# Silu of the gates as h (1 + tanh h), split over ScalarE, VectorE and GpSimd

## The chip, the cores and the metric

The kernel runs on all 8 cores of one Trainium2 chip. Each core takes two of the 16 sequences of the batch and computes them alone; there is no exchange between cores. The metric is the device time of the slowest core, in microseconds (us). Engines: PE is TensorE (PEld its weight loads), ACT is ScalarE, DVE is VectorE, POOL is GpSimd, SP is SyncE, which issues the transfers.

## The reference, cut to what matters

`xn` is the layer norm of `x`; attention with 16 heads of 16 channels runs on it, and a ternary feed-forward net beside it gives one gate for each output channel.

```python
def _ternary_linear(x, w):            # w_q is w rounded to -1, 0, 1
    rms = jnp.sqrt(jnp.sum(x * x, axis=-1, keepdims=True)) / jnp.sqrt(d)
    return jnp.einsum('bsd,fd->bsf', x / (rms + EPS), w_q)

def _ffn(x, w_up, w_down):
    h = jax.nn.gelu(_ternary_linear(x, w_up), approximate=False)
    return _ternary_linear(h, w_down)

s = _attn(xn, ...)                    # softmax(q k / scale) v, then Wo
g = _silu(_ffn(xn, w_up, w_down))     # silu(z) = z / (1 + exp(-z))
return x + s * g
```

## The kernel before

Each core has B = 2 sequences of 1024 tokens. The program has two stages with a barrier of all engines between them (and a third, for inputs out of range, that doesn't run here).

**Stage 1, `project`** (about the first 168 us), runs over N = 4 blocks m of 512 tokens. For each block it makes q, k and v, and the feed-forward net in KF = 8 slices f: `up(m, f)` on PE into one of the two HIDDEN banks of PSUM, `hidden(m, f)` on ACT (Gelu in place at L761, the square at L776 or L770, the upper half in f16 at L780), `lower_hidden(m, f)` on DVE (L897, the lower half), and `down(m, f)` on PE (L574), which adds 8 slices up in the two DOWN banks, 5 and 6. The sum of squares of the hidden values (`sum_of_squares`, L586) gives the token's factor: DVE reads it (`ms_mean`, L950), POOL makes `ms_r` in three steps (`gate_scale`, L1092, L1094, L1099).

`gates(m)` (L750) on ACT reads the DOWN banks in four pieces of 128x256, times the token's factor, and writes the tensor `gate` (`gate_s` in the trace) for that block. It stands one block late: gates(m-1) runs in block m between hidden(m, 3) and hidden(m, 4). It frees the DOWN banks: `down(m, 0)` on PE waits for the semaphore `rd["down"]`, which each of its four pieces raises by one. For the blocks 0 to 2 it only copies (Identity). At the end of stage 1 ACT loads the table for Silu (`want_table`, L683), applies Silu in place to the three blocks (L756), waits for the last factor, runs gates(3) with Silu straight from PSUM, and loads the table for Exp. Each order is written out by hand: `slots` on ACT and POOL, `first_slots`, `second_slots` and `last_slots` on PE and DVE. The last block has `last_slots` in place of `second_slots`, with the products of sampled queries and keys (`sampled`, L168) and their maxima on DVE (L175) among the slices.

DVE also adds up squares (`sq_sum`, L905, two operands in SBUF; in odd blocks the sum lies in a part of `gate_s`), reads the values into `v_ones` (L943), and reads the angle products (`with_angles`, L918), which for block n waits for the stores of q and k of the blocks before. POOL makes the lower halves of q and k (`low_q`, `low_k`, L1108). SP stores them, and from block 1 on loads 48 pieces of the attention's operands (`stack_q`, `stack_k`, L124), in one queue.

**Stage 2, `attend`** (the rest), runs over 8 groups of 4 heads with 16 steps each: scores on PE (L1498), Exp on ACT (L1586), the products with v on PE (L1456). PE's first steps also hold two products that only keep it busy (L1504), whose moving operand is a part of `gate`. POOL forms `gate * bo` and adds it to the residual in `add_bias` (L1756, L1760) once `x_r` is loaded; DVE multiplies the projected output by `gate` from group 2 of a sequence on (L1680, L1667).

Of the kernel before, what the change touches and what calls it, by code (L numbers as in the profile page):

```python
# [204 lines left out]
def build_program(nc, x, pack0, pack1, pack2, buv, wo, bo, wup, wdn, cos, sin, eye16, out):  # L205
# [5 lines left out]
    with ExitStack() as ctx:  # L211
# [9 lines left out]
        gate = kept("gate_s", [P, B, HB, NT, D])  # L221
        qk_max = kept("qk_max", [P, 2 * B * HB])
# [6 lines left out]
        with ExitStack() as part1:  # L229
# [31 lines left out]
            project(nc, sem, sb, part1, B, c, v_ones, gate, qk_max, shared, scores16, sources, wup, wdn, x,  # L261
# [4 lines left out]
        with ExitStack() as part2:  # L266
            attend(nc, sem, part2, block, scores16, repeat, finished, B, x, wo, bo, pack0, v_ones, gate, qk_max,
                   shared, out)
# [3 lines left out]
        with ExitStack() as part3:  # L272
            def sem3(name):
                return part3.enter_context(nc.semaphore(name + "_exact"))

            def sb3(name, shape, dt=F32):
                return part3.enter_context(nc.sbuf_tensor(name + "_exact", shape, dt))

            attend(nc, sem, part3, block, Scores(nc, sem3, sb3, True, thirds_d, B), repeat, finished, B, x, wo, bo,
                   pack0, v_ones, gate, qk_max, shared, out, thirds)  # L280
# [6 lines left out]
def project(nc, sem, sb, ctx, B, c, v_ones, gate, qk_max, shared, sc, sources, wup, wdn, x, halves_d, full_d):  # L287
# [68 lines left out]
    ms_step = sem("ms_step")  # L356
    stored = {part: sem(f"{part}_stored") for part in ("full", "high", "low")}
    LN_STEPS = 8
    MS_STEPS = 3
# [5 lines left out]
    DOWN = [5, 6]  # L365
# [115 lines left out]
    def _(pe):  # L481
# [79 lines left out]
        def down(m, f):  # L561

            if m == 0 and f == 0:
                pe.wait_ge(rd["qk"], 4)
                pe.wait_ge(ternary, 4)
            if m and f == 0:
                pe.wait_ge(rd["down"], NT * m)
            pe.wait_ge(rd["up"], KF * m + f + 1)  # L570
            for t in range(NT):
                out = bank[DOWN[t // 2]][:, t % 2 * D:(t % 2 + 1) * D]
# [107 lines left out]
    def _(act):  # L680
# [62 lines left out]
        def gates(m, function):  # L743
            act.wait_ge(ms_step, MS_STEPS * (m + 1))
            act.wait_ge(mm["down"], KF * (m + 1))
            if m == 0:

                act.wait_ge(ternary, 4)
            for t in range(NT):
                nc.scalar.activation(gate[:, m // HB, m % HB, t], bank[DOWN[t // 2]][:, t % 2 * D:(t % 2 + 1) * D],  # L750
                                     function, scale=ms["r"][:, t:t + 1]).then_inc(rd["down"], 1)

        def silu_of_gates(m):
            act.wait_ge(rd["down"], NT * (m + 1))
            g = gate[:, m // HB, m % HB].rearrange("p t d -> p (t d)")
            nc.scalar.activation(g, g, ACT.Silu)  # L756
# [25 lines left out]
        def slots(m):  # L782
# [18 lines left out]
            if m:  # L801
                gates(m - 1, ACT.Identity)
# [23 lines left out]
        want_table(ACT.Silu, 1)  # L826
        for m in range(N - 1):
            silu_of_gates(m)
        gates(N - 1, ACT.Silu)
        want_table(ACT.Exp, 2)  # L830

    @block.vector
    def _(dve):
# [149 lines left out]
        def second_slots(m):  # L983
            n = m + 1
            lower_hidden(m, 4)
# [15 lines left out]
        def last_slots(m):  # L1001
            for f in range(LAG, KF):
# [7 lines left out]
            mean_square(m)  # L1010

# [27 lines left out]
    def _(pool):  # L1039
# [48 lines left out]
        def gate_scale(m):  # L1088
# [118 lines left out]
def attend(nc, semaphore, ctx, block, sc, repeat, finished, B, x, wo, bo, eye, v_ones, gate, qk_max, shared, out,  # L1207
           thirds=None):
# [7 lines left out]
    def sem(name):  # L1216
        return semaphore(name + suffix)
# [52 lines left out]
    den_max_cleared = sem("den_max_cleared")  # L1270
    largest = sb("largest", [P, 2])
# [157 lines left out]
    def _(pe):  # L1429
# [47 lines left out]
        def group(G):  # L1477
# [6 lines left out]
            for s in range(STEPS):  # L1484
# [6 lines left out]
                for i in range(2):  # L1491
# [10 lines left out]
                    if (n, i) in ((0, 1), (1, 0)):  # L1502

                        nc.tensor.matmul(sums[:], v_ones[:, 0, 0, 0:P // (2 * HD)].rearrange("p h c -> p (h c)"),  # L1504
                                         gate[:, 0, 0, 0:BT // D].rearrange("p t d -> p (t d)"), start=True, stop=True)
# [235 lines left out]
    def _(pool):  # L1741
# [4 lines left out]

        def add_bias(b):

            wait(weights_loaded, 32)
            wait(x_loaded, 16 * HB * (b + 1))  # L1750
# [11 lines left out]
        def program():  # L1762
            for b in range(B):
                add_bias(b)
# [65 lines left out]
```

## Time and profile before

| | |
|---|---|
| Median of three timed runs | 430.76 us (430.13 to 454.02) |
| The profiled execution's own time | 433.15 us |
| Its span, slowest core (core 4) | 430.8 us |
| Spans of the eight cores | 423.8 to 430.8 us |
| Granted TensorE clock of the cores, means | 0.959 to 0.971 |
| PE busy | 388.1 us (90%) |
| ACT busy | 344.3 us (80%) |
| DVE busy | 201.7 us (47%) |
| POOL busy | 118.3 us (27%) |

The span is the time from the first to the last instruction of one core; the execution's own time also holds what lies around it. The 454.02 us was a run with one die at a lower clock. Times of the trace are counted from the start of the span, on core 4 unless another is named. The granted clock is a share of 2.4 GHz: 1.00 is 2.4 GHz and 0.50 is 1.2 GHz.

### The profile page before, as it was taken

The numbers are of one execution on the slowest core, as the hardware profiler recorded it, in microseconds if no ns is written. First come the engines' busy times: TensorE is split into PE (matmuls) and PEld (weight loads), VectorE is DVE, ScalarE is ACT, GpSimd is POOL, SyncE is SP. The second block draws the span as 40 slices with busy tenths as digits, with TensorE's granted clock in tenths as the row PEclk, the third lists the DMA queues.
The fourth block names the chain that finished last, engine by engine and source line by source line (L and its number), as shares of the span: only waits on it lengthen the run. The fifth ranks groups of instructions, "written<-read, shape, count | busy, mean of one in ns | idle before, by whom it ended". The sixth has DMA issues, their size and how long they took to land.

```text
span 430.8 us, 6549 instructions; the slowest of 8 cores (423.8 to 430.8 us)
## 1 busy us (share of the span) xinstructions
PE 388.1 (90%) x2454; PEld 149.0 (35%) x2454; DVE 201.7 (47%) x322; ACT 344.3 (80%) x433; POOL 118.3 (27%) x109
## 2 busy tenths in 40 slices
PE   6896799999979987999888889999999999999982
PEld 6443356656546562211111112222222222223332
DVE  2686885896575760122000271201661243664674
ACT  1557667867735665899999999999999999999950
POOL 7046873974932912000071000000000080000012
PEclk9598899999999995999999999999999999999998
DMA  7824303256822302000511402203204405003103
GB/s 198 263 96 131 115 2 117 80 121 127 191 53 91 107 5 36 15 2 2 115 36 23 102 0 50 75 0 53 73 2 88 134 2 146 2 0 51 26 0 106
DMA packets 24439, 30.53 MB, mean 71 GB/s; under 512 B 5104, under 2 KB 17200, under 8 KB 24400
## 3 DMA queue, kind: packets, MB, share of 16 engines
q1 hardware_dynamic: 24400, 30.04, 27.4%
q8 instruction: 21, 0.34, 0.3%
q14 instruction: 18, 0.15, 0.1%
HBM read 15.50 MB, written 10.55 MB: 60 GB/s over the span
## 4 chain that ended last, share of the span: by engine, by line
PE 34%; ACT 21%; issue 3%; DVE 2%; DVEq 0%
ACT probs L1586 21%; PE sums L1456 18%; PE scores L1498 8%; PE shared L1472 5%; PE sums L1504 1%; PE shared L168 1%; DVE raw L1609 1%; PE scores L1559 0%; DVE gated_bias L1642 0%; DVE x_r L1736 0%; PE scores L1547 0%; PE scores L1525 0%; PE shared L1539 0%; DVE probs L1667 0%; DVE rden_t L1640 0%
## 5 line engine op out<-in xcount | busy, mean ns | idle before, releaser
L1586 ACT ACTIVATE probs<-scores 128x1024 f32<-128x1024 f32 x256 | 240.8, 1066 | 6.9 <-PE scores L1498 4.6
L1456 PE MATMUL sums<-probs,v_ones 128*32 128x512 f32 x1024 | 136.4, 604 | 15.4 <-ACT probs L1586 13.1
L1498 PE MATMUL scores<-stack_q,stack_k 49*128 49x512 f16 x512 | 80.7, 384 | 2.8 <-PEq L229 2.8
L1756 POOL TENSOR_TENSOR gated_bias<-gate_s,bo_s 128x1024 f32<-128x1024 f32 x4 | 9.6, 2401 | 169.9 <-DMA x_r<-in_x 169.5
L761 ACT ACTIVATE bank<-bank 128x512 f32<-128x512 f32 x32 | 18.8, 588 | 37.2 <-PE bank L510 37.2
L1609 DVE COPY raw<-sums 128x512 f32<-128x512 f32 x16 | 11.1, 692 | 75.5 <-PE sums L1456 75.5
L1456 PEld LDWEIGHTS sums<-probs,v_ones 128*32 128x32 f32 x1024 | 20.5, 107 | 74.3 <-ACT probs L1586 73.2
L1498 PEld LDWEIGHTS scores<-stack_q,stack_k 49*128 49x128 f16 x512 | 16.2, 94 | 70.5 <-ACT probs L1586 55.0
L1680 DVE TENSOR_TENSOR gated<-shared,gate_s 128x256 f32<-128x256 f32 x28 | 11.8, 421 | 58.1 <-PE shared L1472 58.1
L510 PE MATMUL bank<-xT,pack 128*128 128x512 f32 x64 | 34.4, 674 | 4.2 <-DVE v_ones L943 2.2
L574 PE MATMUL bank<-wdn_t,h_parts 128*128 128x256 f16 x256 | 32.7, 273 | 1.6 <-DVE h_parts L897 1.6
L510 PE MATMUL bank<-yT,wup_t 128*128 128x512 f16 x128 | 33.5, 384 | 0.0
L1472 PEld LDWEIGHTS shared<-wo_s,o 128*128 128x128 f32 (+1 forms) x112 | 16.6, 187 | 47.0 <-issue 42.8
L574 PEld LDWEIGHTS bank<-wdn_t,h_parts 128*128 128x128 f16 x256 | 24.9, 98 | 14.9 <-issue 9.1
L1631 DVE RECIPROCAL den_s<-den_s 128x256 f32<-128x256 f32 (+1 forms) x16 | 28.0, 1752 | 0.6
L1472 PE MATMUL shared<-wo_s,o 128*128 128x128 f32 (+1 forms) x112 | 27.3, 326 | 0.0
L897 DVE TENSOR_TENSOR h_parts<-bank,h_parts 128x512 f16<-128x512 f32 x32 | 22.0, 687 | 8.5 <-ACT h_parts L780 7.7
L510 PE MATMUL bank<-ct,pack 128*128 128x512 f32 x48 | 24.5, 599 | 0.2 <-DVE rot_q L927 0.2
L1767 POOL TENSOR_TENSOR x_r<-x_r,probs 128x512 f32<-128x512 f32 x3 | 3.8, 1265 | 67.1 <-DVE probs L1667 67.1
L510 PEld LDWEIGHTS bank<-xT,pack 128*128 128x128 f32 x64 | 13.0, 215 | 17.3 <-issue 15.3
L780 ACT CAST h_parts<-bank 128x512 f16<-128x512 f32 x32 | 18.5, 579 | 0.0
L510 PEld LDWEIGHTS bank<-yT,wup_t 128*128 128x128 f16 x128 | 12.6, 100 | 16.8 <-issue 8.5
(133 smaller groups left out, 424.8 us busy)
## 6 DMA issues: line engine op xcount, KB each, us to landing
stack_q<-q_halves SPq DMA_DIRECT2D x48, 64.0 KB, 2.2
stack_k<-k_halves SPq DMA_DIRECT2D x48, 64.0 KB, 2.2
q_full<-rot_q SPq DMA_DIRECT2D x4, 512.0 KB, 4.0
k_full<-rot_k SPq DMA_DIRECT2D x4, 512.0 KB, 5.2
x_r<-in_x SPq DMA_DIRECT2D x4, 512.0 KB, 5.0
out<-x_r SPq DMA_DIRECT2D x8, 256.0 KB, 2.8
den_s<-raw SPq DMA_DIRECT2D x28, 64.0 KB, 2.3
o<-raw SPq DMA_DIRECT2D x28, 64.0 KB, 2.3
```

Of the source, the lines that this page charges most:

```text
L510: last = nc.tensor.matmul(out, w, m, start=(j == 0), stop=(j == len(pairs) - 1))
L574: last = nc.tensor.matmul(out, h_parts[:, i, f, t * P:(t + 1) * P], c["wdn"][:, f], start=(f == 0 and i == 0 and t % 2 == 0), stop=(f == K ...
L761: nc.scalar.activation(h, h, ACT.Gelu).then_inc(gelu_done, 1)
L780: nc.scalar.copy(h_parts[:, 0, f], h).then_inc(hhi_ready, 1)
L897: nc.vector.tensor_tensor(h_parts[:, 1, f], region("up", m, f), h_parts[:, 0, f], ALU.subtract).then_inc(rd["up"], 1)
L1456: last = nc.tensor.matmul(sums[32 * j:32 * j + 32], v_ones[:, b, s % KT, g * GH + j], probs[:, s % 2, j], start=(s % KT == 0), stop=(s % K ...
L1472: mm = nc.tensor.matmul(projected[:, columns], o[rows, k, t * P:(t + 1) * P], wo_s[rows, k, columns], start=True, stop=True)
L1498: mm = nc.tensor.matmul(scores[:, slot(G, s, i), r], sc.stack["k"][rows, g, col, s % KT * P:(s % KT + 1) * P], sc.stack["q"][rows, g, col, ...
L1586: nc.scalar.activation(probs[:, n % 2, 2 * i:2 * i + 2], scores[:, (2 * n + i) % RING], ACT.Exp, scale=SCORE_SCALE).then_inc(exp_done, 1)
L1609: nc.vector.tensor_copy(raw[:, G % 2, half * BT:(half + 1) * BT], sums[:]).then_inc(evacuated, 1)
L1631: nc.vector.reciprocal(den[rows, k, at], den[rows, k, at]).then_inc(rden_ready, 1)
L1680: nc.vector.tensor_tensor(to, projected, gate[:, b, t // NT, t % NT], ALU.mult).then_inc(y_free, 1)
```

## The change

With h = z/2, silu(z) = h (1 + tanh h), and z is the token's factor r times what lies in the DOWN banks, d. So silu(z) = (r/2) d (1 + tanh((r/2) d)). The three factors are computed in three places:

- POOL adds one step to `gate_scale`: `half_scale` = r/2, kept for each block (128x4). Its wait for the DOWN banks to be read, ahead of the last step, goes, since each block has its own factor.
- ACT, `gates(m)`: Tanh in place of Identity or Silu, scaled by `half_scale`; it no longer frees the banks. The Silu table, the three passes over blocks 0 to 2 and the load behind the gates go; one load of the Exp table stands ahead of the last gates.
- DVE, new `gate_products(m)`: two instructions of 128x512, (tanh + 1) times the DOWN bank, which then free the banks.
- POOL, new `finish_gates(b)` at the start of stage 2: four multiplications of 128x1024 by `half_scale`, ahead of `add_bias`.
- The two products of L1504 take a part of `v_ones` as their operand.

```diff
-    MS_STEPS = 3
+    MS_STEPS = 4
@@ PE, down(m, f)
             if m and f == 0:
-                pe.wait_ge(rd["down"], NT * m)
+                pe.wait_ge(rd["down"], 2 * m)
@@ ACT
-        def gates(m, function):
+        def gates(m):
             act.wait_ge(ms_step, MS_STEPS * (m + 1))
             act.wait_ge(mm["down"], KF * (m + 1))
...
-                nc.scalar.activation(gate[:, m // HB, m % HB, t], bank[DOWN[t // 2]][:, t % 2 * D:(t % 2 + 1) * D],
-                                     function, scale=ms["r"][:, t:t + 1]).then_inc(rd["down"], 1)
-
-        def silu_of_gates(m):
-            act.wait_ge(rd["down"], NT * (m + 1))
-            g = gate[:, m // HB, m % HB].rearrange("p t d -> p (t d)")
-            nc.scalar.activation(g, g, ACT.Silu)
+                nc.scalar.activation(gate[:, m // HB, m % HB, t], DOWN[t // 2][:, t % 2 * D:(t % 2 + 1) * D], ACT.Tanh,
+                                     scale=half_scale[:, m // HB, m % HB, t:t + 1]).then_inc(tanh_ready, 1)
...
-        want_table(ACT.Silu, 1)
-        for m in range(N - 1):
-            silu_of_gates(m)
-        gates(N - 1, ACT.Silu)
-        want_table(ACT.Exp, 2)
+        want_table(ACT.Exp, 1)
+        gates(N - 1)
@@ DVE
+        def gate_products(m):
+
+            for i in range(2):
+                dve.wait_ge(tanh_ready, NT * m + 2 * (i + 1))
+                g = gate[:, m // HB, m % HB, 2 * i:2 * i + 2].rearrange("p t d -> p (t d)")
+                nc.vector.scalar_tensor_tensor(g, g, 1.0, DOWN[i][:], ALU.add, ALU.mult).then_inc(rd["down"], 1)
@@ DVE, second_slots(m)
+            if m:
+                gate_products(m - 1)
             lower_hidden(m, 4)
@@ DVE, last_slots(m)
+            gate_products(m - 1)
             for f in range(LAG, KF):
...
             mean_square(m)
+            gate_products(m)
@@ POOL, gate_scale(m)
             pool.wait_ge(ms_step, at + 2)
-            if m:
-
-                pool.wait_ge(rd["down"], NT * m)
             nc.gpsimd.tensor_tensor(ms["r"][:], ms["rmse"][:], c["minus"][:], ALU.pow).then_inc(ms_step, 1)
+            pool.wait_ge(ms_step, at + 3)
+            nc.gpsimd.tensor_tensor(half_scale[:, m // HB, m % HB], ms["r"][:], c["halfs"][:, 0], ALU.mult
+                                    ).then_inc(ms_step, 1)
@@ POOL, stage 2
+        def finish_gates(b):
+
+            for k in range(HB):
+                g = gate[:, b, k]
+                nc.gpsimd.tensor_tensor(g, g, half_scale[:, b, k].unsqueeze(2).broadcast_to([P, NT, D]), ALU.mult
+                                        ).then_inc(gate_finished, 1)
```

How the instructions stand on ACT at the end of stage 1, from the last Gelu on (`bank<-bank`), before:

```order
L761 ACTIVATE bank<-bank 128x512 [waits up_in_psum]
L776 ACTIVATE sq<-bank 128x512 [waits odd_added,gelu_done]
L780 CAST h_parts<-bank 128x512 [waits down_in_psum]
L683 ACT_TABLE_LOAD
L683 ACTIVATE unused<-ones_s 1x1
L756 ACTIVATE gate_s<-gate_s 128x1024 [waits down_read] x3
L750 ACTIVATE gate_s<-bank,ms_r 128x256 [waits down_in_psum,ms_step]
L750 ACTIVATE gate_s<-bank,ms_r 128x256 x3
L683 ACT_TABLE_LOAD
L683 ACTIVATE unused<-ones_s 1x1
```

and in the change:

```order
L759 ACTIVATE bank<-bank 128x512 [waits up_in_psum]
L774 ACTIVATE sq<-bank 128x512 [waits odd_added,gelu_done]
L778 CAST h_parts<-bank 128x512 [waits down_in_psum]
L685 ACT_TABLE_LOAD
L685 ACTIVATE unused<-ones_s 1x1
L753 ACTIVATE gate_s<-bank,half_scale 128x256 [waits down_in_psum,ms_step]
L753 ACTIVATE gate_s<-bank,half_scale 128x256 x3
```

One table load and the three passes are gone; the rest keeps its order. In both programs the whole list of ACT in stage 1 has one more table load, at the start (for Gelu), and none at the gates inside the blocks.

On DVE in the last block, around the slice f = 3 and the new products, in the change:

```order
L892 TENSOR_TENSOR h_parts<-bank,h_parts 128x512 [waits hhi_ready]
L900 TENSOR_TENSOR gate_s<-gate_s,sq 128x512 [waits odd_added,sq_ready]
L938 TENSOR_TENSOR v_ones<-bank,buv_s 128x16x16 [waits v_in_psum]
L938 TENSOR_TENSOR v_ones<-bank,buv_s 128x16x16
L947 SCALAR_TENSOR_TENSOR gate_s<-gate_s,bank 128x512 [waits tanh_ready] x2
L892 TENSOR_TENSOR h_parts<-bank,h_parts 128x512 [waits hhi_ready]
L175 TENSOR_REDUCE maxima<-bank 128x16 [waits sampled_max_full] x3
```

The L947 row is new; the others stood in the same order. The same pair stands at the same place in the blocks 1 and 2, and once more at the very end of DVE's stage 1, behind the last `ms_mean`.

## Rows read from the trace of the kernel before

**Rows 1.** The page's chain of work that ended last, by engine.
```profile
PE 34%; ACT 21%; issue 3%; DVE 2%; DVEq 0%
```

**Rows 2.** Spans and granted clock of two cores.
```profile
core 1: 428.3 us, clock 0.967
...
core 4: 430.8 us, clock 0.959
```

**Rows 3.** Timeline at the end of stage 1: start, us, engine, line, operation [idle before].
```profile
159.06 2.93 ACT L756 ACTIVATE gate_s<-gate_s 128x1024 f32<-128x1024 f32 x3
...
163.16 0.20 POOL L1094 TENSOR_TENSOR ms_rmse<-ms_rms,rms_eps 128x4 f32<-128x4 f32 x1
163.44 1.01 POOL L1099 TENSOR_TENSOR ms_r<-ms_rmse,minus_one 128x4 f32<-128x4 f32 x1
...
164.49 1.57 ACT L750 ACTIVATE gate_s<-bank,ms_r 128x256 f32<-128x256 f32 x4 [2.50 <-POOL ms_r L1099]
166.08 1.28 ACT L683 ACT_TABLE_LOAD   x1
167.37 0.20 ACT L683 ACTIVATE unused<-ones_s 1x1 f32<-1x1 f32 x1
...
168.02 1.04 PE L1498 MATMUL scores<-stack_q,stack_k 49*128 49x512 f16 x4 [2.80 <-PEq L229]
```

**Rows 4.** Timeline in the last block, around the gates of block 2.
```profile
143.42 1.57 ACT L750 ACTIVATE gate_s<-bank,ms_r 128x256 f32<-128x256 f32 x4 [0.72 <-POOL ms_r L1099]
143.94 0.75 DVE L943 TENSOR_TENSOR v_ones<-bank,buv_s 128x256 f32<-128x256 f32 x2
...
145.04 1.77 PEld L574 LDWEIGHTS bank<-wdn_t,h_parts 128*128 128x128 f16 x16 [0.19 <-ACT gate_s L750]
...
146.61 0.69 DVE L897 TENSOR_TENSOR h_parts<-bank,h_parts 128x512 f16<-128x512 f32 x1 [1.93 <-ACT h_parts L780]
...
146.93 1.03 PE L510 MATMUL bank<-yT,wup_t 128*128 128x512 f16 x4
...
148.05 1.79 PE L168 MATMUL bank<-k_diag,q_rows 128*128 128x512 f16 x6
...
152.28 1.03 PE L168 MATMUL bank<-k_diag,q_rows 128*128 128x512 f16 x4
```

**Rows 5.** Timeline in block 1, around the gates of block 0.
```profile
77.97 2.13 POOL L1108 TENSOR_TENSOR low_q<-rot_q,q_rows 128x1024 f16<-128x1024 f32 x1
...
78.40 2.25 DVE L905 TENSOR_TENSOR gate_s<-gate_s,sq 128x512 f32<-128x512 f32 x1
...
80.57 0.74 DVE L943 TENSOR_TENSOR v_ones<-bank,buv_s 128x256 f32<-128x256 f32 x2
...
81.97 0.10 PEld L574 LDWEIGHTS bank<-wdn_t,h_parts 128*128 128x128 f16 x1 [0.24 <-issue]
```

**Rows 6.** Waits of PE from 60 to 150 us: total, times, longest.
```profile
PE bank L504 <- DVE rot_q L918: 1.7, 1, 1.7
PE bank L510 <- DVE rot_q L918: 0.8, 1, 0.8
```

**Rows 7.** The same waits on core 7.
```profile
PE bank L510 <- DVE rot_q L918: 0.2, 1, 0.2
```

**Rows 8.** Timeline: what DVE waits for at 120 us, and SP's queue ahead of it.
```profile
82.67 0.51 SPq L431 DMA_DIRECT2D k_halves<-low_k  x1
...
120.57 1.28 DVE L918 SCALAR_TENSOR_TENSOR rot_q<-bank,pack,angles 128x1024 f32<-128x1024 f32 x1 [7.24 <-DMA k_full<-rot_k]
```

**Rows 9.** Groups of DVE's instructions by line and form, 60 to 168 us.
```profile
L927 DVE SCALAR_TENSOR_TENSOR rot_k<-bank,pack,rot_k 128x512 f32<-128x512 f32 x6 | 4.5, 751 | 5.3 <-PE bank L510 5.3
```

**Rows 10.** Timeline of POOL in stage 2, its first instruction there.
```profile
217.51 2.40 POOL L1756 TENSOR_TENSOR gated_bias<-gate_s,bo_s 128x1024 f32<-128x1024 f32 x1 [53.05 <-DMA x_r<-in_x]
```

**Rows 11.** Windows: stretch, length; busy us (instructions) of PE, PEld, DVE, ACT, POOL; granted clock; DMA share, GB/s.
```profile
60.00:120.00 60.00, 60.00 (x330) 37.34 (x329) 41.64 (x60) 44.57 (x81) 39.76 (x35) 1.00 0.49 119
...
168.00:174.00 6.00, 5.98 (x12) 1.56 (x12) 1.08 (x4) 2.96 (x3) 0.00 (x0) 0.50 0.48 87
```

More of the change, by code:

```diff
@@ L260, in build_program @@
             }
-            project(nc, sem, sb, part1, B, c, v_ones, gate, qk_max, shared, scores16, sources, wup, wdn, x,
+            project(nc, sem, sb, part1, B, c, v_ones, gate, half_scale, qk_max, shared, scores16, sources, wup, wdn, x,
                     halves_d, full_d)
@@ L266, in build_program @@
         with ExitStack() as part2:
-            attend(nc, sem, part2, block, scores16, repeat, finished, B, x, wo, bo, pack0, v_ones, gate, qk_max,
-                   shared, out)
+            attend(nc, sem, part2, block, scores16, repeat, finished, B, x, wo, bo, pack0, v_ones, gate, half_scale,
+                   qk_max, shared, out)
         fast.close()
@@ L279, in build_program @@
             attend(nc, sem, part3, block, Scores(nc, sem3, sb3, True, thirds_d, B), repeat, finished, B, x, wo, bo,
-                   pack0, v_ones, gate, qk_max, shared, out, thirds)
+                   pack0, v_ones, gate, half_scale, qk_max, shared, out, thirds)
         @block.sync
@@ L284, in _, with project @@
             sp.wait_ge(finished["out_stored"], out_stores(B))
-def project(nc, sem, sb, ctx, B, c, v_ones, gate, qk_max, shared, sc, sources, wup, wdn, x, halves_d, full_d):
+def project(nc, sem, sb, ctx, B, c, v_ones, gate, half_scale, qk_max, shared, sc, sources, wup, wdn, x, halves_d, full_d):
     N = B * HB
@@ L364, in project @@
     PAIR = [2, 3, 4]
-    DOWN = [5, 6]
+    DOWN = [bank[5], bank[6]]
     order = [(("xT", 0, 0), 3), (("xT", 0, 1), 4), (("ct", 0, 0), 5), (("ct", 0, 1), 6), (("qk", 0, 0), 0),
@@ L568, in down @@
             if m and f == 0:
-                pe.wait_ge(rd["down"], NT * m)
+                pe.wait_ge(rd["down"], 2 * m)
             pe.wait_ge(rd["up"], KF * m + f + 1)
             for t in range(NT):
-                out = bank[DOWN[t // 2]][:, t % 2 * D:(t % 2 + 1) * D]
+                out = DOWN[t // 2][:, t % 2 * D:(t % 2 + 1) * D]
                 for i in range(2):
@@ L801, in slots @@
             if m:
-                gates(m - 1, ACT.Identity)
+                gates(m - 1)
             hidden(m, 4)
@@ L1204, in split_thirds, with attend @@
     return {"move": move, "split": split, "stored": (stored, 48 * len(jobs))}
-def attend(nc, semaphore, ctx, block, sc, repeat, finished, B, x, wo, bo, eye, v_ones, gate, qk_max, shared, out,
-           thirds=None):
+def attend(nc, semaphore, ctx, block, sc, repeat, finished, B, x, wo, bo, eye, v_ones, gate, half_scale, qk_max, shared,
+           out, thirds=None):
     exact = sc.exact
@@ L1504, in group @@
                         nc.tensor.matmul(sums[:], v_ones[:, 0, 0, 0:P // (2 * HD)].rearrange("p h c -> p (h c)"),
-                                         gate[:, 0, 0, 0:BT // D].rearrange("p t d -> p (t d)"), start=True, stop=True)
+                                         v_ones[:, 0, 1].rearrange("p h c -> p (h c)"), start=True, stop=True)
                 if more:
@@ L1745, in wait @@
             pool.sem_inc(pool_passed)
+        def finish_gates(b):
[3 more added lines that the diff above has]
+                                        ).then_inc(gate_finished, 1)
         def add_bias(b):
             wait(weights_loaded, 32)
+            if not exact:
+                wait(gate_finished, HB * (b + 1))
             wait(x_loaded, 16 * HB * (b + 1))
@@ L1762, in program @@
         def program():
+            if not exact:
+                for b in range(B):
+                    finish_gates(b)
             for b in range(B):
```

3 lines of the change are left out of this document (added).

## The prediction

> **What bounds the kernel now.** I read the chain of work first [rows 1]: PE and ACT carry it, DVE has 2%, POOL nothing. Stage 2 is a chain of scores, Exp and products with v in which no gate is on the way, so a change to the gates can move time in stage 1, at the barrier, or where stage 2 begins. Of stage 1 I read the windows [rows 11]: from 60 to 120 us PE is busy for 60.00 of 60 us while DVE, ACT and POOL have idle time. There whatever holds PE back is paid, and what ACT does beside it is not. The end of stage 1 is read from the timeline [rows 3]: the three Silu passes (2.93 us from 159.06) end at 161.99, and ACT then stands idle for 2.50 us until POOL has the factor. So they cost nothing. What follows the factor is on the path: `ms_r` ends at 164.45, the gates at 166.06, the load of the Exp table and its first use at 167.57, and PE's first scores stand at 168.02. Last I looked at who waits for the DOWN banks, as these now become free later: PE at 145.04 [rows 4] and at 81.97 [rows 5].
>
> **At the barrier: what goes and what comes.** Behind the last gates go 167.57 - 166.06 = 1.51 us of table load and first use [rows 3]. In their place DVE's second product has to follow the last Tanh. The trace has no (tanh + 1) times a bank; the nearest row is the same operation of 128x512 with one operand in PSUM and one in SBUF, 751 ns [rows 9]. A pass of the same size with two operands is L897, 0.69 us [rows 4], as the lower bound; the upper one is 1.51, twice the row. I take 0.75, and 0.05 for the wait, so 0.80. The first product lies beside the third and fourth Tanh. Ahead of the gates comes `half_scale`: one POOL step of 128x4, which runs for 0.20 us, and 0.28 from its start to the next one's (163.16 to 163.44) [rows 3]. Tanh in place of Silu from PSUM: same shape, same operands, 1.57 us for four as now, and the same for Identity, whose four also took 1.57 [rows 4]. Barrier: -1.51 + 0.80 + 0.28 = **-0.43 us**.
>
> The new Exp load ahead of the gates stands where the Silu load stood, with the idle 2.50 us and the freed 2.93 us behind it; it costs nothing.
>
> **In the last block: the banks come free later.** Before, ACT's gates of block 2 run from 143.42 to 144.99 and PE loads at 145.04, 0.19 us late already [rows 4]. Now POOL's step moves the gates to 143.70 to 145.27. DVE is free from v_ones at 144.69; two products take it to 144.69 + 1.50 = 146.19, behind the last Tanh by 0.92. PE can load at about 146.25: 1.2 us later. Who waits behind it: the whole queue of PE, `up(3, 5)` at 146.93 first, thus ACT's next Gelu, and the sampled products at 148.05. Some of it is given back there: those six take 1.79 us where four take 1.03 [rows 4], so at that rate six would take 1.55 or less; they wait for DVE's maxima for at least 0.24, and with PE's overlap of one instruction with the next up to 0.6. The maxima themselves start behind `lower_hidden(3, 4)`, for which ACT is later by only 0.28. I take 0.5 given back: **+0.7 us**, bounds 0.6 and 1.2. DVE's next work, L897 at 146.61, had 1.93 us of idle time ahead of it, enough for 1.50 of products: nothing lost there.
>
> **In blocks 1 and 2** the same two products stand ahead of `lower_hidden(m, 4)`. Here DVE is held by something else: its sum of squares, L905, takes 2.25 us beside POOL's low_q, which takes 2.13 [rows 5], where a pass of that size takes 0.69 [rows 4]: it ends 0.55 behind low_q. The Trainium skill, GPSIMD Engine Reference, section 1 Specifications, has the rule: the two engines share SBUF interfaces, and contend where a Vector instruction has two inputs in SBUF; the trace agrees, 2.25 against 0.69. `half_scale` moves low_q to 78.25, still ahead of L905 at 78.40, so v_ones ends at 81.31 + 0.28 = 81.59, the products at 83.09, and PE, which loads at 81.97 now, is held for 1.1 us. Twice: 2.2 us. On this core it is absorbed, since PE waits for DVE's angle products for 1.7 and 0.8 us around 122 and 124 us [rows 6]. Those are late not because of PE: DVE waits for 7.24 us, until 120.57, for a store that SP issues behind its 48 loads of `stack_q` and `stack_k`, and these start behind the store of low_k at 82.67 [rows 8]. That store is behind POOL's new step: **+0.28 us**. If L905 took its turn ahead of low_q instead (the margin is 0.15 us), DVE would be 1.6 us earlier and PE not held; that changes nothing at 120.57.
>
> **Stage 2.** POOL's four products of 128x1024 by about 2.40 us [rows 10] are 9.6 us, from 168 to 178. What hides them: POOL idle for 53.05 us, until x_r is loaded at 217.51. DVE in this stretch reads PSUM or fills constants, and nothing of it is waited for before 172. Without that cover DVE would be held by up to 2.4 us. The new operand of L1504 has the same size and type: nothing.
>
> **The sum** against the profiled span of 430.8 us: -0.43 + 0.7 + 0.28 = **+0.55**, so 431.35, and 433.7 for the profiled execution (433.15 now, 2.4 above the median of 430.76). The median of the timed runs goes to **431.3 us**. With a product of 0.69 in the two places on the path it is 0.4; with one of 1.51 it is 2.8 (0.76 more behind the last Tanh, 1.5 in the last block); with nothing given back 0.5 more. The middle blocks are a rival, below.
>
> **The rivals.**
> - *The stalls in blocks 1 and 2 are paid.* Core 4 has 2.5 us of slack, but on core 7 PE waits only 0.2 us for the angle products [rows 7]. If the slowest core is one like it: 2.2 - 0.2 + 0.7 - 0.43 = +2.3, 433.1 us. Against it: core 1, the next slowest I show, is 2.5 us below core 4 [rows 2], so a core without slack has to be near the slowest first.
> - *Everything in stage 1 is hidden and the barrier's gain shows*: PE's stall in the last block is given back wholly: -0.43 + 0.28 = -0.15, 430.6 us; and if the store chain isn't moved either, 430.3.
> - *The clock.* TensorE ran at half clock (0.50, 1.2 GHz) from 168 to 174 with 5.98 us busy [rows 11]. The end of stage 1 moves by less than 1 us, but the clock's return may fall elsewhere. All of that stretch at full clock would be 3.0 us less, a like stretch more at half 3.0 us more; I count 1.5 to either side: 429.8 or 432.8.
> - *Slower by over 2%: Tanh brings table loads into the blocks.* If Gelu and Tanh need different tables, each of three gates inside the blocks has two loads of 1.28 us [rows 3] ahead of the next Gelu: 3 x 2.56 = 7.7 us on ACT and, with PE without idle time [rows 11], on the path: 439.0 us or above. It decides with one load in a block. The Trainium skill, ScalarE: Activation LUTs, section Table sets: the hidden batching unit, speaks for it: it lists tanh with the sets of exp and of sigmoid, and gelu as the anchor of another. Against it: the list of instructions of the changed program has no load at these gates, where it does show the loads for Gelu and for Exp.
> - *POOL's products hold DVE in stage 2*: a wait of one POOL instruction, 2.4 us, on a sampled maximum that PE waits for: 433.7 us. Against it: those maxima read PSUM, and instructions with an operand there show no wait beside POOL (v_ones 0.74 and 0.75 for two, [rows 4, 5]).
>
> **How the numbers follow.** Forecast (431.3, with 430.9 to 432.0 of its own) 0.50; all hidden 0.16; stalls paid 0.15; clock 0.13; POOL holds DVE 0.04; table loads 0.02. The range from 429.6 to 433.2 takes in the clock's and the paid stalls' cases and leaves out the last two and the tails of the clock. Over 2% is 8.6 us, about what a measurement of this kernel can tell from no change: only table loads reach it. Faster 0.01, same 0.97, slower 0.02.
>
> **What would show it.** Behind the last Tanh about 0.8 us of DVE and no load, and the first scores about 0.55 us later than 168.02: right for the barrier and the sum. PE waiting in the last block for the L947 products by about 1.2 us, and in blocks 1 and 2 by about 1 us each; the waits for `rot_q` shorter by as much. POOL ending its four products near 178 us. The prediction is wrong if table loads stand inside the blocks, if a product takes well over 0.75 us (beside POOL above all), if PE's waits for `rot_q` don't shrink, or if Exp in stage 2 slows down beside POOL.

## The result, and the profile after

The changed kernel takes 431.7 us (median, the fastest 430.91), the kernel before 430.2 in the runs beside it: a ratio of 1.0032, 95% interval 1.0019 to 1.0045. It is 1.4 us slower, 0.8 to 1.9. That lies in the range that was forecast and on its slow side: the forecast had +0.55. In some executions of every kernel one die runs at a lower granted clock and the time is 20 us and more longer; the times and ratios here leave these out, except on the chip of e5 to e7, which ran all kernels at a lower clock. The profiled execution took 431.24 us with a span of 428.7.

The page of the changed kernel, engine sums:

```profile
PE 384.4 (90%) x2454; PEld 147.2 (34%) x2454; DVE 206.2 (48%) x330; ACT 340.1 (79%) x428; POOL 126.2 (29%) x117
```

The chain of work reads as in [rows 1], to the percent. A difference of 1.4 us isn't to be found in shares. It isn't in the spans of one profile either: the mean over the cores is 427.1 us before and 426.7 after, because block 2 is up to 3 us longer on single cores that wait for stores, and how many do differs from one execution to the next. It shows when the span is cut at instructions that every block has once. DVE's `ms_mean` is one: it is the first thing that follows a block's sum of squares, and nothing of the gates of its own block is ahead of it. Timeline of the changed kernel, core 6, these four and PE's first scores (start, us, engine, line, operation, idle before):

```profile
72.45 0.16 DVE L952 TENSOR_SCALAR ms_mean<-bank 128x4 f32<-128x4 f32 x1 [0.91 <-PE bank L588]
104.08 0.16 DVE L952 TENSOR_SCALAR ms_mean<-bank 128x4 f32<-128x4 f32 x1 [0.91 <-PE bank L588]
135.71 0.16 DVE L952 TENSOR_SCALAR ms_mean<-bank 128x4 f32<-128x4 f32 x1 [1.00 <-PE bank L588]
161.18 0.16 DVE L952 TENSOR_SCALAR ms_mean<-bank 128x4 f32<-128x4 f32 x1 [2.23 <-PE bank L588]
166.88 1.04 PE L1505 MATMUL scores<-stack_q,stack_k 49*128 49x512 f16 x4 [4.00 <-PEq L230]
```

The same five of the kernel before, on core 3:

```profile
69.37 0.16 DVE L950 TENSOR_SCALAR ms_mean<-bank 128x4 f32<-128x4 f32 x1 [0.89 <-PE bank L586]
100.57 0.16 DVE L950 TENSOR_SCALAR ms_mean<-bank 128x4 f32<-128x4 f32 x1 [0.89 <-PE bank L586]
131.84 0.16 DVE L950 TENSOR_SCALAR ms_mean<-bank 128x4 f32<-128x4 f32 x1 [1.00 <-PE bank L586]
156.39 0.16 DVE L950 TENSOR_SCALAR ms_mean<-bank 128x4 f32<-128x4 f32 x1 [2.23 <-PE bank L586]
162.59 0.61 PE L1498 MATMUL scores<-stack_q,stack_k 49*128 49x512 f16 x4 [2.80 <-PEq L229]
```

Where cores of one profile differ, it is by waits for stores or by clock, which only add; so I compare the least of the eight cores for each stretch. In us:

| stretch, from `ms_mean` to the next | before | after | difference |
|---|---|---|---|
| block 1 (gates of block 0) | 31.20 | 31.63 | +0.43 |
| block 2 (gates of block 1) | 31.20 | 31.63 | +0.43 |
| last block (gates of block 2) | 24.54 | 25.46 | +0.92 |
| barrier, to the first scores | 6.19 | 5.71 | -0.48 |
| sum | | | +1.30 |

The sum is +1.3 where the times say +1.4. Block 1 and the barrier are the same on all eight cores of a profile, within 0.03 us. From the first scores to the end of the span it is, as a mean over the cores, 261.8 us before and 262.1 after, single cores being up to 1.7 us apart, so no loss can be told there.

**The barrier**, core 6, timeline:

```profile
163.88 0.20 POOL L1104 TENSOR_TENSOR half_scale<-ms_r,halfs 128x4 f32<-128x4 f32 x1
164.11 1.57 ACT L753 ACTIVATE gate_s<-bank,half_scale 128x256 f32<-128x256 f32 x4 [4.97 <-POOL half_scale L1104]
164.99 1.42 DVE L947 SCALAR_TENSOR_TENSOR gate_s<-gate_s,bank 128x512 f32<-128x512 f32 x2 [3.65 <-ACT gate_s L753]
166.72 7.44 POOL L1758 TENSOR_TENSOR gate_s<-gate_s,half_scale 128x1024 f32<-128x1024 f32 x4 [2.63 <-POOLq L230]
```

The last Tanh ends at 165.68 and the scores stand at 166.88, 1.20 us later. In [rows 3] it was 1.96 (166.06 to 168.02): the table load is gone, one product of 0.68 us has come, and the step of POOL is ahead. POOL ends its four products at 174.16.

**The last block**, same view:

```profile
142.41 0.68 DVE L900 TENSOR_TENSOR gate_s<-gate_s,sq 128x512 f32<-128x512 f32 x1
142.53 0.62 POOL L1104 TENSOR_TENSOR half_scale<-ms_r,halfs 128x4 f32<-128x4 f32 x1
...
143.18 1.57 ACT L753 ACTIVATE gate_s<-bank,half_scale 128x256 f32<-128x256 f32 x4 [1.42 <-POOL half_scale L1104]
...
144.05 1.42 DVE L947 SCALAR_TENSOR_TENSOR gate_s<-gate_s,bank 128x512 f32<-128x512 f32 x2 [0.30 <-ACT gate_s L753]
...
145.53 1.92 PE L576 MATMUL bank<-wdn_t,h_parts 128*128 128x256 f16 x16 [1.11 <-DVE gate_s L947]
```

ACT has waited 1.42 us for POOL where [rows 4] have 0.72; the step that costs 0.20 us at the barrier took 0.62 here. PE then stands for 1.11 us until DVE's second product is done. The same matmuls in the kernel before, core 4, and the reading of the sum of squares that they are counted from:

```profile
136.64 0.16 DVE L950 TENSOR_SCALAR ms_mean<-bank 128x4 f32<-128x4 f32 x1 [1.00 <-PE bank L586]
...
145.18 1.91 PE L574 MATMUL bank<-wdn_t,h_parts 128*128 128x256 f16 x16
```

From `ms_mean` to this matmul it is 8.54 us before (145.18 - 136.64) and 9.82 after (145.53 - 135.71), on every core of either profile within 0.01. From `ms_mean` to the first matmul of the sum of squares (L586, L588) it is 22.66 and 23.58 on every core, again within 0.01: the 0.92 of the table.

**Block 1**, same view:

```profile
79.27 0.20 POOL L1104 TENSOR_TENSOR half_scale<-ms_r,halfs 128x4 f32<-128x4 f32 x1
79.42 2.13 POOL L1114 TENSOR_TENSOR low_q<-rot_q,q_rows 128x1024 f16<-128x1024 f32 x1
...
79.59 2.50 DVE L900 TENSOR_TENSOR gate_s<-gate_s,sq 128x512 f32<-128x512 f32 x1
...
82.02 0.74 DVE L938 TENSOR_TENSOR v_ones<-bank,buv_s 128x256 f32<-128x256 f32 x2
...
82.68 1.27 DVE L947 SCALAR_TENSOR_TENSOR gate_s<-gate_s,bank 128x512 f32<-128x512 f32 x2
...
84.01 0.83 PE L576 MATMUL bank<-wdn_t,h_parts 128*128 128x256 f16 x6 [0.26 <-DVE gate_s L947]
```

DVE comes to the products late, behind low_q, as forecast from [rows 5]. But PE's matmul waits for only 0.26 us. In the kernel before, core 4, the matmul stands 0.43 us behind the weight load at 81.97 that [rows 5] show:

```profile
82.40 1.04 PE L574 MATMUL bank<-wdn_t,h_parts 128*128 128x256 f16 x8
```

The waits of PE from 60 to 170 us, core 6 (total, times, longest):

```profile
PE scores L1505 <- PEq L230: 4.0, 1, 4.0
PE bank L576 <- DVE h_parts L892: 1.6, 1, 1.6
PE bank L576 <- DVE gate_s L947: 1.6, 3, 1.1
...
```

Three waits for the new products, 1.6 us together, so some 0.5 in blocks 1 and 2. On this core no wait for `rot_q`, as in [rows 6], is there.

### The profile page after: what moved, and what is told of

It is laid out like the page before. It is cut to its first block, busy times and chain, and to the rows that moved or that the text cites. A ratio compares the mean times of both kernels' runs of the same rounds, so it can differ in the third digit from the quotient of the medians.

```text
span 428.7 us, 6559 instructions; the slowest of 8 cores (424.2 to 428.7 us)
## 1 busy us (share of the span) xinstructions
PE 384.4 (90%) x2454; PEld 147.2 (34%) x2454; DVE 206.2 (48%) x330; ACT 340.1 (79%) x428; POOL 126.2 (29%) x117
## 4 chain that ended last, share of the span: by engine, by line
PE 34%; ACT 21%; issue 3%; DVE 2%; DVEq 0%
ACT probs L1593 21%; PE sums L1463 18%; PE scores L1505 8%; PE shared L1479 5%; PE shared L168 1%; DVE raw L1616 1%; PE sums L1511 1%; PE scores L1566 0%; DVE gated_bias L1649 0%; DVE x_r L1743 0%; PE scores L1554 0%; DVE probs L1674 0%; PE scores L1532 0%; PE shared L1546 0%; DVE rden_t L1647 0%
## 5 line engine op out<-in xcount | busy, mean ns | idle before, releaser
L1772 POOL TENSOR_TENSOR gated_bias<-gate_s,bo_s 128x1024 f32<-128x1024 f32 x4 | 9.5, 2367 | 158.5 <-DMA x_r<-in_x 158.1
L576 PE MATMUL bank<-wdn_t,h_parts 128*128 128x256 f16 x256 | 32.7, 273 | 3.2 <-DVE h_parts L892 1.6
L576 PEld LDWEIGHTS bank<-wdn_t,h_parts 128*128 128x128 f16 x256 | 24.6, 98 | 17.4 <-issue 8.1
```

## The experiments

The theory after the result: PE's stall at the DOWN banks is the cost, in all three blocks; it has two parts, DVE's products behind the Tanhs and POOL's `half_scale` step ahead of them; the barrier's gain is real. The rivals: the loss is in stage 2 (POOL's products), or the stalls are absorbed and something else costs. The table collects what the profiles gave, as above the least over eight cores, in us; "sum" is the difference to the kernel before over the four stretches.

| kernel | block 1 | block 2 | last block | barrier | sum |
|---|---|---|---|---|---|
| before | 31.20 | 31.20 | 24.54 | 6.19 | |
| changed | 31.63 | 31.63 | 25.46 | 5.71 | +1.30 |
| e1_no_step | 31.36 | 31.37 | 24.93 | 5.43 | -0.04 |
| e2_bank_wait | 31.20 | 31.20 | 25.24 | 5.71 | +0.22 |
| e3_hold | 31.63 | 31.62 | 26.06 | 5.71 | +1.89 |
| e4_no_finish | 31.63 | 31.63 | 25.47 | 5.71 | +1.31 |
| e9_changed_fast | 31.62 | 31.64 | 25.46 | 5.70 | +1.29 |
| e10_both_again | 31.20 | 31.20 | 24.54 | 5.42 | -0.77 |
| e8_split_again | 31.20 | 31.20 | 24.53 | 4.89 | -1.31 |

**e1_no_step: the factor without POOL's extra step.** The 2 is put into the mean (4/F in place of 1/F) and into the epsilon, so that POOL's last step gives `half_scale` itself.

```diff
-            nc.vector.tensor_scalar(ms["mean"][:], region("ss", m, 0)[:, 0:NT], 1.0 / F, None, ALU.mult
+            nc.vector.tensor_scalar(ms["mean"][:], region("ss", m, 0)[:, 0:NT], 4.0 / F, None, ALU.mult
...
-            nc.gpsimd.tensor_tensor(ms["r"][:], ms["rmse"][:], c["minus"][:], ALU.pow).then_inc(ms_step, 1)
-            pool.wait_ge(ms_step, at + 3)
-            nc.gpsimd.tensor_tensor(half_scale[:, m // HB, m % HB], ms["r"][:], c["halfs"][:, 0], ALU.mult
+            nc.gpsimd.tensor_tensor(half_scale[:, m // HB, m % HB], ms["rmse"][:], c["minus"][:], ALU.pow
```

> The changed kernel without POOL's new step: DVE scales the mean by 4/F in place of 1/F and the last power of POOL gives r/2 at once. Read by the stretches between two readings of the sum of squares (ms_mean), in which the changed kernel takes 31.63, 31.63 and 25.46 us against 31.20, 31.20 and 24.55 before, and from the last one to the first scores, 5.71 against 6.19. Theory (what is lost is PE's wait for DVE's products, and POOL's step is only a part of it): last block 25.1, blocks 1 and 2 about 31.35 (products earlier by 0.25), barrier 5.43; in all about 1.2 us less than the changed kernel, so even with the kernel before. Rival (the products cost nothing, the new step ahead of the gates is what holds PE): 24.55, 31.20 and 5.43. Rival (stage 2 is where it is lost): the stretches shrink as in the first theory, yet the time stays 1 us above the kernel before.

Measured: 430.4 us against 430.9, ratio 0.9985 [0.9966, 1.0005]. Timeline of its last block, core 3:

```profile
140.35 1.57 ACT L753 ACTIVATE gate_s<-bank,half_scale 128x256 f32<-128x256 f32 x4 [0.71 <-POOL half_scale L1102]
...
141.54 1.28 DVE L947 SCALAR_TENSOR_TENSOR gate_s<-gate_s,bank 128x512 f32<-128x512 f32 x2
...
142.88 1.92 PE L576 MATMUL bank<-wdn_t,h_parts 128*128 128x256 f16 x16 [0.59 <-DVE gate_s L947]
```

ACT's wait is back at the 0.72 of [rows 4] (0.71), and PE's stall halved, 1.11 to 0.59. The step alone was worth 0.53 us in the last block, 0.27 and 0.26 in the blocks before and 0.28 at the barrier, 1.34 in all: as much as the whole loss, for a step that runs for 0.20 us. The rival that the products cost nothing (24.55 and 31.20) is out.

**e2_bank_wait: PE waits for one DOWN bank at a time.** The first two groups of a block's down projection write bank 0, so they need only DVE's first product.

```diff
-            if m and f == 0:
-                pe.wait_ge(rd["down"], 2 * m)
             pe.wait_ge(rd["up"], KF * m + f + 1)
             for t in range(NT):
+                if m and f == 0 and t % 2 == 0:
+                    pe.wait_ge(rd["down"], 2 * (m - 1) + t // 2 + 1)
```

> The changed kernel, but PE waits for each DOWN bank apart: down(m, 0) begins its tokens 0 and 1 after the first product and waits for the second only ahead of tokens 2 and 3. Theory (PE waits for the second product): four products of 128x256 run up to 0.43 us earlier: blocks 1 and 2 back at 31.20, the last block at 25.0 to 25.1, barrier unchanged at 5.71; in all 1.3 us less than the changed kernel. Rival (PE is held by something that is later than the first product too, or the stall is paid in weight loads): 31.63 and 25.46 stay.

Measured: only two times at full clock, 431.3 and 431.7 us, beside a median of 430.9 (from 429.8) of the kernel before; they are too few for a ratio and show no gain. The profile does: blocks 1 and 2 take 31.20 us again, so all of their +0.43 hung on the wait for the second bank. The last block is 0.22 shorter than in the changed kernel, where 0.4 was expected. The wait of PE that is left, core 2:

```profile
PE bank L576 <- DVE gate_s L947: 0.5, 1, 0.5
```

One wait in place of three.

**e3_hold: the stall made longer.** One copy of a bank between the two products of block 2.

```diff
                 dve.wait_ge(tanh_ready, NT * m + 2 * (i + 1))
+                if m == N - 2 and i == 1:
+                    nc.vector.tensor_copy(xn[:, 0:2].rearrange("p t d -> p (t d)"), DOWN[1][:])
```

> The changed kernel with one more DVE copy of 128x512 from the DOWN bank into an idle tile, between the two products of block 2 (in the last block): the banks come free about 0.6 us later. Theory (what PE waits for in the last block is paid in full once the sampled products no longer wait for DVE's maxima; 0.5 us had been given back already): last block 25.46 + 0.6 = 26.05. Rival (half of every stall is given back behind it, as I counted): 25.75. Rival (PE has slack elsewhere): 25.46.

Measured: 433.0 us, a single time at full clock; timeline of core 2, last block:

```profile
143.75 0.69 DVE L949 SCALAR_TENSOR_TENSOR gate_s<-gate_s,bank 128x512 f32<-128x512 f32 x1 [0.30 <-ACT gate_s L753]
...
144.48 0.69 DVE L947 COPY xn<-bank 128x512 f32<-128x512 f32 x1
145.09 0.68 DVE L949 SCALAR_TENSOR_TENSOR gate_s<-gate_s,bank 128x512 f32<-128x512 f32 x1
...
145.82 2.78 PE L576 MATMUL bank<-wdn_t,h_parts 128*128 128x256 f16 x16 [1.71 <-DVE gate_s L949]
```

PE's stall grows from 1.11 to 1.71, and the last block from 25.46 to 26.06: the added 0.60 is paid in full. Nothing more is given back; what could be given back was used up by the first part of the stall.

**e4_no_finish: no products of POOL in stage 2.** The four multiplications by the token's factor and the wait for them are left out; the output lacks this factor.

```diff
         def program():
-            if not exact:
-                for b in range(B):
-                    finish_gates(b)
```

> The changed kernel without POOL's four multiplications at the start of stage 2, so that the gates lack the token's factor and the output is not the reference's. Theory (they are hidden): stage 2, from the first scores to the end, and the four stretches of stage 1 as in the changed kernel, the time within 0.2 us of it. Rival (POOL beside ACT, DVE and PE slows the start of stage 2): 0.5 us or more less than the changed kernel, in stage 2 alone.

Measured: 431.8 us, ratio 1.0026 [0.9998, 1.0055]; nothing shows that it is faster than the changed kernel with its 1.0032. The four stretches are those of the changed kernel, and from the first scores to the end there are, as a mean over the cores, 261.6 us against 262.1, where single cores of this run lie between 259.3 and 263.4. So no part of the loss is shown in stage 2, and the four stretches hold all of it.

**e5_both, e6_split and e7_changed_again** ran on a chip that granted TensorE less clock to every kernel; the kernel before took 453.6 us there. e5 is e1 and e2 together; e6 has the factor of e1 but the wait for both banks, and goes further, with the thought that the engine which reads the banks first should free them: in blocks 0 to 2 ACT copies h = (r/2) d out of the banks, as before the change; Tanh of these runs in the slots where the Silu passes stood, into memory that is idle there; in the last block ACT takes Tanh of one bank while DVE scales the other, then they change places; POOL joins the parts in stage 2, in eight passes. The idle memory is that of `x_r`, so the load of the residual in stage 2 now waits for POOL's passes. e7 is the changed kernel as it is.

```diff
+                if last and t == 2:
+                    act.wait_ge(halves_done, 2)
-                nc.scalar.activation(gate[:, m // HB, m % HB, t], DOWN[t // 2][:, t % 2 * D:(t % 2 + 1) * D], ACT.Tanh,
-                                     scale=half_scale[:, m // HB, m % HB, t:t + 1]).then_inc(tanh_ready, 1)
+                nc.scalar.activation((shelf if last else gate)[:, m // HB, m % HB, t],
+                                     DOWN[t // 2][:, t % 2 * D:(t % 2 + 1) * D], ACT.Tanh if last else ACT.Identity,
+                                     scale=half_scale[:, m // HB, m % HB, t:t + 1]).then_inc(rd["down"], 1)
...
+        def last_halves():
+            for t in (2, 3, 0, 1):
+                if t == 0:
+                    dve.wait_ge(rd["down"], NT * m + 2)
+                nc.vector.tensor_scalar(gate[:, m // HB, m % HB, t], DOWN[t // 2][:, t % 2 * D:(t % 2 + 1) * D],
+                                        half_scale[:, m // HB, m % HB, t:t + 1], None, ALU.mult
...
+                nc.gpsimd.tensor_tensor(shelf[:, b, k], shelf[:, b, k], gate[:, b, k], ALU.mult
...
+                nc.gpsimd.tensor_tensor(gate[:, b, k], gate[:, b, k], shelf[:, b, k], ALU.add
```

> The changed kernel with both of the first two edits: no new POOL step, and PE waits for each DOWN bank apart. Theory (three costs that add up: products behind the gates, POOL's step, the wait for both banks): blocks 1 and 2 at 31.20, the last block at 24.7 (24.94 without the step, less 0.2 as for the wait alone), barrier 5.43: 0.6 us less than the kernel before, about 1.9 less than the changed kernel. Rival (they overlap: whichever is gone, the other holds PE): last block 24.94, and 0.3 less than before.

> The same formula with nothing of DVE's behind the banks: in blocks 0 to 2 ACT copies h = (r/2) d as the kernel before copies r d, which frees the banks; Tanh of the three blocks goes into idle memory in the time in which the Silu passes ran; for the last block DVE writes h from one bank while ACT takes Tanh of the other, then they change banks; POOL forms h + h tanh h at the start of stage 2 in eight instructions. No new POOL step ahead of the gates. Theory (the changed kernel loses by the products that free the banks, and gains by the table load at the barrier): 31.20, 31.20 and 24.55 as before, barrier 6.19 - 1.51 = 4.7: 1.5 us less than the kernel before, ratio 0.9965. Rival (the barrier's gain is bound by something else than the chain factor, gates, table load): barrier 5.4 or more, ratio 0.998. Rival (eight POOL instructions in stage 2 hurt): the gain of stage 1 given back there.

> The changed kernel itself on the chip of the two runs beside it. Theory: 31.63, 31.63, 25.46 and 5.71, ratio 1.003 to the kernel before. Rival (the 1.4 us lie in what varies from run to run, the wait for the stores in block 2 above all): a ratio of 1.000.

Measured: 0.9987 [0.9967, 1.0007], 0.9958 [0.9937, 0.9979] and 1.0009 [0.9992, 1.0026]. Only e6 is clear of no change. The changed kernel's interval reaches to no loss and overlaps the first one's (1.0019 to 1.0045), and one of e7's 13 times, 443.2 us, lies 9 us below all others; that it lost less here is likely, and not shown by the times. A window of e7, core 2, within block 1 (length; busy us of PE, PEld, DVE, ACT, POOL; granted clock; DMA share, GB/s), and all that PE waited for from 70 to 195 us:

```profile
72.00:100.00 28.00, 28.00 (x131) 16.60 (x131) 19.69 (x33) 17.54 (x31) 20.62 (x21) 0.81 0.38 104
```

```profile
PE scores L1505 <- PEq L230: 3.2, 1, 3.2
PE bank L576 <- DVE h_parts L892: 1.5, 1, 1.5
```

And the same window of the same kernel at full clock, e9_changed_fast, core 2:

```profile
72.00:100.00 28.00, 27.75 (x152) 16.82 (x149) 24.28 (x36) 22.00 (x40) 22.58 (x23) 1.00 0.50 113
```

At a granted clock of 0.81 (the mean of the stretch) PE is busy for 28.00 of 28 us and no wait for the products is among its waits; block 2 takes 37.87 us in e5, e6 and e7 alike. A slower PE comes to the banks when DVE has freed them already. In the last block this is not quite so, though the list of waits has nothing of it: from `ms_mean` to the first matmul of `down(3, 0)` it is 10.21 us in e7, core 2,

```profile
148.47 0.16 DVE L952 TENSOR_SCALAR ms_mean<-bank 128x4 f32<-128x4 f32 x1 [1.71 <-PE bank L588]
...
158.68 2.27 PE L576 MATMUL bank<-wdn_t,h_parts 128*128 128x256 f16 x16
```

and 9.90 in e6, core 6:

```profile
152.29 0.16 DVE L969 TENSOR_SCALAR ms_mean<-bank 128x4 f32<-128x4 f32 x1 [1.71 <-PE bank L589]
...
162.19 2.27 PE L577 MATMUL bank<-wdn_t,h_parts 128*128 128x256 f16 x16
```

These 0.31 us are there on all eight cores of e7, and still at the first matmul of the sum of squares (26.02 against 25.71). So the stall that costs 0.43, 0.43 and 0.92 us at full clock costs 0, 0 and 0.31 here. The kernel before has no profile on this chip; e6, whose blocks are those of the kernel before at full clock, stands in for it. The comparison of times had to be made again at full clock.

**e8_split_again, e9_changed_fast, e10_both_again**: e6, the changed kernel and e5 once more, at full clock.

> The split version (copies in the blocks, Tanh in the idle time, products on POOL in stage 2) on another chip. If TensorE's granted clock is 1.00 in the blocks there, the stretches should be those of the kernel before, 31.20, 31.20 and 24.55, and the barrier 4.89 as on the first chip: 1.3 us less than before, ratio 0.997. If the clock is about 0.81 there, 0.4% less as on the first chip. Rival (the gain on the first chip came from the lower clock): no gain at a clock of 1.00.

> The changed kernel beside it, for the same chip and runs. At a clock of 1.00 in the blocks: 31.63, 31.63, 25.46, 5.71, ratio 1.003. At about 0.81: 37.87 in blocks 1 and 2, as in the other versions, since PE then comes to the banks later than DVE's products, ratio 1.001. Rival: the ratio does not depend on the clock.

> The changed kernel without POOL's step and with a wait for each DOWN bank, on this chip. At a clock of 1.00: blocks 1 and 2 at 31.20, last block 24.7 where the two costs add up, 24.94 where they overlap, barrier 5.43; 0.4 to 0.6 us less than the kernel before.

Measured: e8 429.1 us against 430.4, ratio 0.996 [0.9935, 0.9985]; e9 431.7, 1.0026 [0.9998, 1.0054]; e10 0.9993 [0.9952, 1.0033]. e8 is 1.7 us faster than the kernel before (0.6 to 2.8), where its stretches give 1.3. e9 repeats the first result within its interval, less sharply (by itself it just includes no change), and all four stretches to 0.01. e10's interval, 3.5 us wide, holds the -0.77 of its stretches and also no change. Waits of PE in e10, 60 to 170 us, core 2:

```profile
PE scores L1504 <- PEq L230: 2.4, 1, 2.4
PE bank L512 <- DVE rot_q L913: 1.6, 1, 1.6
PE bank L576 <- DVE h_parts L892: 1.6, 1, 1.6
...
```

The wait for the products is gone, and with it all of the loss in the blocks. In the last block this was not expected: e1 alone took 0.53 off it and e2 alone 0.22, and 24.7 to 24.94 was forecast, but both together take off the whole 0.92. PE still comes to `down(3, 0)` 0.24 us late (8.78 us behind `ms_mean`, within 0.01 on all cores), and all of that is given back behind it. Barrier of e8, core 2, timeline:

```profile
162.50 1.75 ACT L757 ACTIVATE shelf<-bank,half_scale 128x256 f32<-128x256 f32 x4 [1.86 <-POOL half_scale L1116]
162.50 1.75 DVE L962 TENSOR_SCALAR gate_s<-bank,half_scale 128x256 f32<-128x256 f32 x4 [2.51 <-POOL half_scale L1116]
164.56 4.65 POOL L1773 TENSOR_TENSOR shelf<-shelf,gate_s 128x1024 f32<-128x1024 f32 x2 [2.10 <-POOLq L231]
...
164.73 1.04 PE L1521 MATMUL scores<-stack_q,stack_k 49*128 49x512 f16 x4 [3.19 <-PEq L231]
```

ACT and DVE read the two banks side by side for 1.75 us, and no product stands behind the last Tanh: from `ms_mean` to the scores 4.89 us, 1.30 less than before. That is 0.2 more than the 4.7 forecast for e6, most of which is the reading of both banks in turns (1.75 us where ACT alone takes 1.57). POOL's eight passes of about 2.4 us are hidden in stage 2, like the four of the changed kernel.

## Why the prediction was right or wrong

**Right in its range and at the barrier, low in the sum: +0.55 forecast, +1.3 by the stretches, +1.4 by the times. Its step that the stalls of blocks 1 and 2 are absorbed was wrong.** The range (429.6 to 433.2) was wide enough to hold this error, and the sum was kept near by two errors of opposite sign, 0.86 us too little and 0.28 too much; that much is luck. Point by point, with its own steps:

- *Barrier, -0.43.* Measured -0.48. Both terms hold: the load's 1.51 us went, the product and POOL's step came. A product takes 0.68 us (1.42 for two with the wait between) where 0.75 was taken from [rows 9], so the lower bound, 0.69, was the better row. e1 measures the step: 5.71 against 5.43, the 0.28 that [rows 3] gave.
- *Last block, +0.7.* Measured +0.92. The stall itself is there, for the reason that was given. Mis-sized was the step of POOL, taken as 0.28 from the barrier: here it cost 0.70 (ACT's wait 0.72 to 1.42), and e1 shows 0.53 of the 0.92 to be its. PE's matmul came 1.28 us later (8.54 to 9.82), near the 1.2 that was forecast. The give-back was smaller than the 0.5 forecast: behind the first six sampled products PE is only 0.70 us late (its next matmul of L576 stands 13.73 us behind `ms_mean`, before 13.03), but at the next four it loses 0.22 again, since DVE's maxima start 1.14 us later than before (15.56 against 14.42) and PE now waits for them; 0.36 is left. e3 shows that there is no more of it.
- *Blocks 1 and 2: held for 1.1 us each, and absorbed.* Wrong twice. The stall is 0.43 each, not 1.1: the step compared DVE's end with PE's **weight load** at 81.97 [rows 5], which stands 0.43 ahead of the matmul at 82.40, and it is the matmul that has to wait. The other part is the products, which took 1.27 us together where 1.50 was put in. And it isn't absorbed. The forecast counted on PE's waits for `rot_q` [rows 6], 2.5 us on core 4. In the profile of the changed kernel seven of the eight cores have next to no such slack in block 2 (it takes 31.63 to 31.87 us there). And where cores wait for `rot_q`, the stall is in most cases paid on top: block 2 then takes 33.22 to 33.25 us on fifteen cores of the kernel before, e2, e8 and e10, which have no stall there, and 33.65 to 33.67 on eight cores of e3, e4 and e9, which have it.

  The reason stands in the kernel before, core 1. The store comes late, so DVE's sum of squares L905, which has two operands in SBUF, falls onto POOL's L1078:

```profile
120.88 1.26 POOL L1078 TENSOR_TENSOR sq_sum<-sq_sum,sq 128x512 f32<-128x512 f32 x1 [1.88 <-ACT sq L776]
...
120.99 1.70 DVE L905 TENSOR_TENSOR sq_sum<-sq_sum,sq 128x512 f32<-128x512 f32 x1
```

  L905 takes 1.70 us in place of 0.68 and ends 0.55 behind POOL. On core 5 it starts 0.7 later and ends at the same distance, so DVE's next `rot_q`, for which PE waits, no longer follows the store but POOL, and POOL waits for ACT (`sq`), which is part of the block and moves with PE. In e3, core 0, the same pair stands at 121.02 and 121.34, ends 0.55 apart again, and everything behind it is 0.44 later counted from `ms_mean` (19.99 us to the next `rot_q` against 19.55). Only where the store itself sets DVE's time, ahead of POOL's instruction (block 2 between 31.2 and 33.2 us) or behind it (core 4 before, 34.17 us), could the stall be absorbed as forecast; no run here puts that to the test. The rival "stalls in blocks 1 and 2 are paid" had the right idea with the same wrong size (433.1 us).
- *The store chain, +0.28.* No such term of its own was found. low_k, ahead of the store, does end 0.25 us later, but with POOL's step (e2) and without it (e10) block 2 takes the same 31.20 us, or 33.23 where cores wait.
- *Stage 2, nothing.* Right: e4 without the four products gains nothing that can be told. They took 7.44 us together, not 9.6.
- *No table loads in the blocks.* Right. All loads of ACT from the start to 170 us, core 6, timeline:

```profile
0.74 1.28 ACT L685 ACT_TABLE_LOAD   x1 [0.74 <-PEq L1838]
157.65 1.28 ACT L685 ACT_TABLE_LOAD   x1
```

  The first serves Gelu and Tanh, the second is the one for Exp. The Trainium skill, ScalarE: Activation LUTs, section Table sets: the hidden batching unit, has tanh in the sets of exp and sigmoid and gelu as the anchor of another. The trace doesn't agree where the two are mixed: Gelu and Tanh alternate in three blocks without a load, so one load serves both, and the measurement decides.
- *The clock*: mean granted clock 0.967 to 0.971 over the cores, where the cores before have 0.959 to 0.971. The slowest cores of the timed runs have 0.966 on average, those of the kernel before on the chip of e1 0.964 and on that of e8 0.965; nothing to explain by it.

So the sum is: +0.43 twice, +0.92, -0.48. Of the 0.75 us that the forecast missed, 0.86 came from blocks 1 and 2, 0.22 from the last block, -0.05 from the barrier and -0.28 from the store chain.

Open: the times tell the signs of the changed kernel and of e8, and no single term of the sum; the terms rest on the profiles, one execution of each kernel.

## What to carry to other kernels

The engine that reads an accumulation bank frees it, so put the cheapest reader there, as early as it can be, and do what combines values later, where engines are idle: e8 does just that and turns +1.4 us into -1.7. Wait for the one bank that the next matmul writes, not for all of them; and fold constants into steps that exist, as a 0.20 us step on the way to the bank was worth 1.34 us over four places. The parts of a stall don't add up: 0.53 and 0.22 alone were 0.92 together. To size a stall of PE, compare with its matmul, not with the weight load that was pulled ahead, and count slack only if it is there on the slowest core of more than one run and what ends it doesn't move with the stall.

## What the runs showed of the hardware

- A GpSimd step of 128x4 took 0.20 us alone and 0.62 beside DVE's L900 (142.41 to 143.09), ending 0.06 behind it; in block 1 it is DVE's L900 that takes 2.50 us and ends 0.54 behind POOL's low_q. Either engine can be the one that waits. The Trainium skill, SBUF — State Buffer, section Who interferes with whom, says that a Vector instruction with two SBUF inputs contends with a GpSimd instruction that reads SBUF; both rows agree. The instruction that had to wait ended 0.06 to 0.55 us behind the other, so it pays for the rest of the other's run, also if it is the smallest step.
- A scalar-tensor-tensor of 128x512 with one operand in PSUM took 0.68 us in stage 1, less than the 751 ns of L927, which also reads a scalar for each partition from a tile.
- GpSimd's 128x1024 product with a factor broadcast along the row took 1.89 us, with a full second operand 2.37 (the changed kernel's L1758 and L1772).
- What a stall costs depends on the granted clock: at full clock the products cost 0.43, 0.43 and 0.92 us in the three blocks, at 0.81 nothing in two of them and 0.31 in the last.
- A list of waits can miss a hold: e7's has no wait for the products, yet PE comes to them 0.31 us later than in e6. A distance between two instructions that every kernel has (`ms_mean` to the matmul) shows it.
